# Scores of an image pair on row tiles, new orders for TensorE, ScalarE and VectorE, batch-norm columns in one table, small operations on GpSimd

**Trace summary.** One profiled execution on the slowest core, in us unless ns is written; L12 is line 12 of the kernel. 1 busy time (PEld: TensorE's weight loads), 2 busy tenths in 40 slices (PEclk: granted clock), 3 DMA queues, 4 the chain that ended last, 5 costly groups with the idle time before them and its releaser, 6 DMA issues.

```text
span 115.6 us, 2179 instructions
## 1 busy us (share of the span) xinstructions
PE 105.2 (91%) x804; PEld 64.1 (55%) x804; DVE 73.6 (64%) x190; ACT 55.9 (48%) x145; POOL 32.7 (28%) x38
## 2 busy tenths in 40 slices
PE   4989999899999998979988899999999999899960
PEld 1466957485968686746426379466632222367520
DVE  2057999987888868997895998882252513400382
ACT  2246975679697978684512102005283826200220
POOL 8993000808080830000000086893000020200000
PEclk9999999999999999999999999999999999999999
DMA  3990000000000000000000000000000000000005
GB/s 92 297 364 17 0 0 0 0 6 6 0 0 0 0 0 6 0 0 0 0 6 0 0 3 0 0 6 0 0 0 0 0 0 0 6 0 6 0 0 181
DMA packets 1593, 2.88 MB, mean 25 GB/s; under 512 B 176, under 2 KB 1200, under 8 KB 1584
## 3 DMA queue, kind: packets, MB, share of 16 engines
q1 hardware_dynamic: 1152, 2.08, 5.3%
q10 hardware_dynamic: 432, 0.67, 1.7%
HBM read 2.23 MB, written 0.52 MB: 24 GB/s over the span
## 4 chain that ended last, share of the span: by engine, by line
PE 65%; DVE 12%; ACT 11%; issue 6%; DMA 3%; ACTq 0%; DVEq 0%
PE bank L890 6%; PE quad L860 5%; PE bank L1061 5%; PE quad L1131 5%; PE quad L1036 4%; PE duo L1087 4%; ACT prob L418 4%; PE quad L1100 3%; PE bank L1111 3%; PE duo L981 3%; DMA p<-in_p 3%; PE duo L962 2%; PE duo L1131 2%; ACT probT L425 2%; DVE nmax L592 2%
## 5 line engine op out<-in xcount | busy, mean ns | idle before, releaser
L418 ACT ACTIVATE prob<-quad,nmax 128x256 f32<-128x256 f32 x32 | 14.9, 470 | 6.6 <-DVE nmax L592 6.1
L860 PE MATMUL quad<-kz,q 128*128 128x256 f32 x64 | 16.4, 383 | 0.3 <-ACT kz L407 0.3
L592 DVE TENSOR_REDUCE nmax<-quad 128x2 f32<-128x512 f32 x16 | 11.0, 690 | 5.1 <-PE quad L860 4.9
L860 PEld LDWEIGHTS quad<-kz,q 128*128 128x128 f32 x64 | 11.5, 190 | 2.1 <-issue 0.5
L374 POOL TENSOR_TENSOR avsum<-qkprod 128x384 f32<-128x384 f32 x4 | 4.0, 1000 | 26.0 <-DVE qkprod L729 26.0
L601 DVE TENSOR_SCALAR probn<-prob,rrec 128x256 f32<-128x256 f32 x32 | 9.9, 351 | 0.6
L1131 PE MATMUL quad<-pads,ctaps 32*32 32x512 f32 x144 | 9.2, 595 | 0.0
L1131 PE MATMUL bank<-pads,ctaps 32*32 32x512 f32 x72 | 9.2, 596 | 0.0
L1131 PE MATMUL duo<-pads,ctaps 32*32 32x512 f32 x72 | 8.8, 593 | 0.0
L357 POOL TENSOR_TENSOR grs<-gvar,minus_half 128x1 f32<-128x1 f32 x4 | 2.7, 682 | 20.6 <-DVE gvar L623 20.6
L890 PE MATMUL bank<-probT,v 128*64 128x256 f32 x56 | 7.6, 392 | 1.0 <-ACT probT L425 1.0
(11 more groups left out here) (171 smaller groups left out, 233.5 us busy)
## 6 DMA issues: line engine op xcount, KB each, us to landing
p<-in_p SPq DMA_DIRECT2D x1, 1010.0 KB, 7.2
xT<-in_xT SPq DMA_DIRECT2D x4, 128.0 KB, 4.1
p<-in_p ACTq DMA_DIRECT2D x1, 448.0 KB, 5.2
out_dram<-xT SPq DMA_DIRECT2D x1, 256.0 KB, 2.1
out_dram<-xT SPq DMA_DIRECT2D x2, 128.0 KB, 1.7
pv<-in_pv ACTq DMA_DIRECT2D x1, 128.0 KB, 3.4
p<-in_p ACTq DMA_DIRECT2D x1, 77.0 KB, 3.0
```

The source lines that it names most:

```text
L418: s.activation(prob[:, n % 3, b, :], S_BANK[n % 3][:, b * TOK:(b + 1) * TOK], ACT.Exp, bias=nmax[:, n, b:b + 1], accum_out=rsum[:, n, b:b ...
L592: v.tensor_reduce(nmax[:, n, :], S_BANK[n % 3].rearrange("p (b m) -> p b m", b=BLK), AX.X, ALU.max, negate=True).then_inc(max_ready, 1)
L860: ins = mm(S_BANK[n % 3][:, b * TOK:(b + 1) * TOK], q[:, b * 128:b * 128 + 128], k, start=True, stop=True)
```

**Timings so far.**

- median of 3 runs: 118.19 us (117.38 to 118.20)
- the profiled execution's own time: 117.42 us
- its span, first to last instruction: 115.6 us
- instructions: 2179
- granted TensorE clock: 1.00

**Reference program.**

```
L0: q, k = relu(x wq + bq), relu(x wk + bk)    (8 channels)     v = x wv + bv
    x = softmax(q k^T) v + x                   (per image, 256 x 256 scores)
L1: h = group_norm(x), 32 groups of 2 channels
    q, k, v = h Wq + bq, h Wk + bk, h Wv + bv  (64 channels)
    x = x + (softmax(q k^T / 8) v) Wo + bo     (per image, 256 x 256 scores)
L2: attention of 8 heads over 7 hexagonal neighbours, layer norm, MLP of 256, layer norm
L3: 1x1 conv to 128, batch norm, relu; 3x3 grouped conv (32 groups), batch norm, relu;
    1x1 conv to 64, + x, relu
```

**Change tried.**

1. **Scores of a pair.** `kz0` and `kz1` go, with their two memsets. Keys of a whole pair are written in one operation (L0 on DVE, L1 on ACT). `scores(p)` now takes a pair: the two images' matmuls use their own partitions of queries and keys alone (32 in L0, 64 in L1), alternate, and write to two banks. Four banks hold scores, so one bank is left for transposes, and `transposes(n)` waits for the copy of n - 1.
2. **Orders.** PE, ACT and DVE now run in rounds u of one pair. In round u, PE does transposes of pair u, `attend` of pair u - 1 and scores of pair u + 2; DVE does maxes of pair u + 1. The values' projection of L0 moves behind the first scores, and its second half to another bank.
3. **Small operations.** The batch-norm columns come in one table of 25 columns in `p2`, and nine instructions on GpSimd work out everything that stood in DVE's queue; they follow the fourth border.
4. `project2(2, 2)` and `project2(3, 2)` move ahead of `head_sums(2)`.

The core of the diff (renamed semaphores and the packing of inputs are left out):

```diff
-        S_BANK = bank[0:3]
-        T_BANK = bank[3:5]
+        S_BANK = bank[0:4]
+        T_BANK = bank[4]
...
-            g.memset(flat(kz0[:, :, :]), 0.0).then_inc(zeroed, 1)
-            g.memset(flat(kz1[:, :, :]), 0.0).then_inc(zeroed, 1)
...
+            g.tensor_scalar(bnr[:, :], bn["v"], EPS_BN, None, ALU.add).then_inc(pool_step, 1)
+            g.tensor_tensor(bnv[:, :], bn["b"], bn["m"], ALU.subtract).then_inc(pool_step, 1)
+            pool.wait_ge(pool_step, 5)
+            g.tensor_tensor(bnr[:, :], bnr[:, :], minus_half[:, :], ALU.pow).then_inc(pool_step, 1)
+            g.tensor_scalar(w1g[:, :], table["w1T"], col("L2_conv_g1"), None, ALU.mult)
+            g.tensor_scalar(centre_g[:, :], centre, col("L2_conv_g1"), None, ALU.mult)
+            g.tensor_tensor(b3f[:, :], col("L3_conv_b3"), col("L2_conv_beta2"), ALU.add).then_inc(affine_w, 1)
...
+            queries0(0)
+            exps(0)
+            exps(1)
+            exps(2)
+            queries0(1)
+            exps(3)
+            for u in range(ROUNDS):
+                copy_probT(2 * u)
+                if 0 < u < ROUNDS - 1:
+                    exps(2 * u + 2)
+                if 2 <= u < STEADY:
+                    keys_queries1(u - 2)
+                if u >= STEADY:
+                    keys_queries2(u - STEADY)
+                copy_probT(2 * u + 1)
+                if 0 < u < ROUNDS - 1:
+                    exps(2 * u + 3)
+                if 2 <= u < STEADY:
+                    values1(u - 2)
+                if u >= STEADY:
+                    values2(u - STEADY)
...
+            keys0(0)
+            maxes(0)
+            maxes(1)
+            maxes(2)
+            normalise(0)
+            keys0(1)
+            maxes(3)
+            normalise(1)
+            normalise(2)
+            values0(0)
+            for u in range(1, ROUNDS):
+                if u < ROUNDS - 1:
+                    maxes(2 * u + 2)
+                else:
+                    key_products(0, (0,))
+                normalise(2 * u + 1)
+                residual(u - 1)
+                if u <= PAIRS:
+                    stats(u - 1)
+                if u == 1:
+                    values0(1)
+                if u < ROUNDS - 1:
+                    maxes(2 * u + 3)
+                if u <= PAIRS:
+                    group_variance(u - 1)
+                if u < ROUNDS - 1:
+                    normalise(2 * u + 2)
+                if u == 1:
+                    prepared()
+                if u <= PAIRS:
+                    group_norm(u - 1)
...
+            def scores(p):
+                if p >= 2:
+                    pe.wait_ge(exp_done, BLK * (2 * p - 2))
...
+                    q, k, height, first = q1[:, p - PAIRS, :], k1[:, p - PAIRS, :], 64, 0
                 for b in range(BLK):
+                    for i in range(2):
+                        own = slice(first + height * i, first + height * i + height)
+                        ins = mm(S_BANK[2 * (p % 2) + i][:, b * TOK:(b + 1) * TOK], q[own, b * 128:b * 128 + 128],
+                                 k[own, :], start=True, stop=True)
...
+            project0(0)
+            scores(0)
+            scores(1)
+            project0(1)
+            project0_values(0)
+            transposes(0)
+            scores(2)
+            transposes(1)
+            scores(3)
...
             head_sums(1)
-            head_sums(2)
             project2(2, 2)
             project2(3, 2)
+            head_sums(2)
```

More of the change, by code:

```diff
@@ L109, in build @@
         c3 = table["c3"].rearrange("p (c m) -> p c m", c=CHUNKS)
-        bn2 = {name: table["bn2"][:, CHUNKS * k:CHUNKS * k + CHUNKS] for k, name in enumerate(TURNED)}
+        bn = {name: table["bn"][:, (1 + CHUNKS) * k:(1 + CHUNKS) * (k + 1)] for k, name in enumerate(BN_PARTS)}
         wvo1 = sb("wvo1", 128, 128)
@@ L262, in build @@
         NATT = 2 * IMAGES
-        QK2_SLOTS, V2_SLOTS = (13, 15), (14, 16)
-        L0_BANKS = (bank[6], bank[7], bank[5])
+        ROUNDS = NATT // 2
+        STEADY = 2 + PAIRS
+        L0_BANKS = (bank[6], bank[7])
+        V0_BANKS = (bank[5], bank[7])
         PREP_BANK = bank[5]
@@ L401, in queries0 @@
                 s.activation(q0[:, gr, :], qb[:, 0:TOK], ACT.Relu, bias=col("L0_conv_bq")).then_inc(q0_sb, 1)
-            def keys0(gr):
-                kb = L0_BANKS[1]
-                for n in range(2):
-                    h = slice(32 * n, 32 * n + 32)
-                    s.activation(kz0[h, 4 * gr + n, :], kb[h, 0:TOK], ACT.Relu,
-                                 bias=col("L0_conv_bk")[h]).then_inc(kz0_act, 1)
-            queries0(0)
-            keys0(0)
             def exps(n):
@@ L434, in keys_queries1 @@
                 act.wait_ge(qkv1_ps, 3 * j + 2)
-                for i in range(2):
-                    h = slice(64 * i, 64 * i + 64)
-                    s.activation(kz1[h, 2 * j + i, :], W_BANK[1][h, 0:TOK], ACT.Identity,
-                                 bias=col("L1_conv_bk")[h]).then_inc(k1_sb, 1)
+                s.activation(k1[:, j, :], W_BANK[1][:, 0:TOK], ACT.Identity, bias=col("L1_conv_bk"))\
+                    .then_inc(k1_sb, 1)
             def values1(j):
@@ L707, in shifted_scores @@
+            key_products(0, (1, 2))
+            key_products(1, (0,))
+            residual(ROUNDS - 1)
+            key_products(1, (1, 2))
             def shifted_scores(gr):
@@ L982, in exp_sums @@
                 ins.then_inc(hexsum_ps, 1)
-            for n in range(NATT):
-                if n < NATT:
-                    scores(n)
-                if n == 2:
-                    project0(1)
-                if n == 3:
-                    project0_values(1)
-                if n in (5, 7, 9, 11):
-                    group_stats((n - 5) // 2)
-                if n in (7, 9, 11, 13):
-                    project1_values((n - 7) // 2)
-                if n >= 2:
-                    transposes(n - 2)
-                if n == PREPARE:
-                    prepare()
-                if n >= 4 and n % 2 == 0:
-                    attend((n - 4) // 2)
-                if n in (6, 8, 10, 12):
-                    project1((n - 6) // 2)
-                if n in QK2_SLOTS:
-                    project2(QK2_SLOTS.index(n), 0)
-                    project2(QK2_SLOTS.index(n), 1)
-                if n == V2_SLOTS[0]:
-                    project2(0, 2)
-            transposes(NATT - 2)
-            project2(1, 2)
-            transposes(NATT - 1)
-            attend(NATT // 2 - 2)
-            attend(NATT // 2 - 1)
+            project0(0)
[7 more added lines that the diff above has]
+            scores(3)
+            for u in range(1, ROUNDS):
+                transposes(2 * u)
+                attend(u - 1)
+                if u == 1:
+                    project0_values(1)
+                if 2 <= u < STEADY:
+                    project1(u - 2)
+                if u >= STEADY:
+                    project2(u - STEADY, 0)
+                    project2(u - STEADY, 1)
+                transposes(2 * u + 1)
+                if u <= PAIRS:
+                    group_stats(u - 1)
+                if u == 1:
+                    prepare()
+                if 2 <= u < STEADY:
+                    project1_values(u - 2)
+                if u >= STEADY:
+                    project2(u - STEADY, 2)
+                if 2 <= u < STEADY:
+                    scores(u + 2)
+            attend(ROUNDS - 1)
             project2(2, 0)
@@ L1221, in packed_inputs @@
         part["vcol"][:, COL[name]] = np.concatenate([f[name], f[name]])
-    for name in VEC128:
-        part["vcol"][:, COL[name]] = f[name]
     for k in range(3):
```

177 lines of the change are left out of this document (49 added, 128 removed).

**After the run.**

| | before | changed |
|---|---|---|
| median | 117.78 us (117.17 to 118.20, 4 runs) | 114.00 us (113.36 to 114.58, 4 runs) |
| the profiled execution, and its span | 117.42, 115.6 us | 114.58, 112.7 us |
| granted TensorE clock of it | 1.00 | 0.97 |

The account below looks back on a forecast made before the run. Busy shares and the chain pointed at TensorE (91%), but VectorE's hT, held by GpSimd's fills, was to pace the changed rounds. -0.8 + 1.1 - 1.5 - 0.8 = -2.0 made 117.4 into 115.4; given 115.8, range 111.9 to 118.2.

Parts of the forecast that it names:

- Steady rounds: Three attention rounds between hT of pair 0 and pair 3: 6.27 us each against 5.90, 1.1 us lost.
- rival B: Attention rounds: the border fill doesn't hold hT, or only by 0.5; rounds 5.3 to 5.8, 113 to 114.4 us; chance 0.22.
- Start: From the kernel's start to hT of pair 0: 0.8 us won, between 0 and 1.6.
- A pair's scores in L1: Paired score matmuls on TensorE: 0.86 + 0.2 and 0.2 behind them, 1.26 against 1.72, a gain of 0.46 a pair.
- Rival C: Scores of two images don't run side by side on TensorE: 0.7 a pair, 2.4 us in all, 118.2; chance 0.11.
- rival F: Paired scores on TensorE cost 0.86 and nothing more: 0.4 less for four pairs, 114.2; chance 0.03.
- hT(3) to the last `attend`: End of the attention part, no fill in the way: 13.2 us becomes 11.5 to 11.7, 1.5 won.
- turn to L2: First exponential of L2 no longer waits for v of pair 2: 0.8 us won, between 0.3 and 1.0.
- Small operations: Nine GpSimd instructions behind the last fill can hold one VectorE scaling for up to 0.8 us; taken as nothing.
- Rival E: Attention rounds: the fill holds the second probn too; 1.1 us a round, four rounds, 120.2; chance 0.07.
- rival D: Attention rounds: TensorE's clock falls to half as it pauses while hT stands; 11 us more, 126; chance 0.03.
- Behind the reciprocal at 62.98: L2 from its first reciprocal to the end: the old order, so the gain stays; change 0.

Follow-up runs that it names:

- Scaling later: The changed kernel with two tiny VectorE reciprocals between gbi and hT of every pair, so hT starts later against the border fill: 116.21 us, ratio 0.9866.
- full rows: The changed kernel with scores taken over all 128 partitions instead of the image's own 32 or 64: 117.0 us, ratio 0.9924.
- the old kernel without fills: The kernel before with its four GpSimd border fills moved ahead of GpSimd's loop of the group norm: 118.45 us, ratio 1.0064.
- part 4 undone: The changed kernel with `head_sums(2)` ahead of the two projections of values again, as before: 113.69 us, ratio 0.9627.
- the rows later: The changed kernel with `batch_norm_rows` moved behind `out_sums(0)`: 115.22 us.
- the filler: The changed kernel with one 128x512 matmul of zeros in the midst of `prepare2`: 114.71 us.
- the pieces: The changed kernel with the thin matmuls of L2 in three pieces between wide ones: 117.61 us.

**Why the prediction was right or wrong.**

**Right in sign and size, by terms that partly cancelled.** 1.8 us lie between 115.8 and 114.0. The errors in the span: the start 0.7 too small, the rounds 2.5 too dear, and the fall of the clock, 2.3, not in the sum; together the 0.9 between the span forecast, 113.6, and the one measured, 112.7. The rest is that 115.8 was given for the sum's 115.4, and that the profiled execution took 0.6 more than the median. Without that fall its time would have been some 112.3, near the lower end of the range. So that the size came out is in good part luck: the rounds and the clock were missed by 2.5 and 2.3 in opposite directions.

**Steady rounds: the failed step.** The prediction said "hT had to wait for the fill anyway", and in the forecast kernel that hT stands until GpSimd's has ended. It put 2.70 from gvar's end to hT's end in both. Two things were wrong in it. First, in the earlier trace rows hT ends 0.15 behind the fill but lasts 0.42, its plain duration: it started so late, 1.64 behind the fill's start, that it would have ended there without a fill. Only the first pair's hT, 0.92, was. One row of four carried the step. Second, a fill holds hT in two bursts with a gap between. By taking nmax (0.69) from in front of hT, the change moved hT into the gap (0.84 to 0.85 behind the fill's start); from gvar's end to hT's end it was 1.91 instead of 2.70. "Scaling later" moved it out again and got 6.20 of the forecast 6.27, so the sum of the round was right for a case that didn't come about. What came is rival B, rounds of 5.3 to 5.8, with its mechanism: 5.42.

The Trainium skill, GPSIMD Engine Reference, section Key points, has GpSimd contend with VectorE's instructions in a 2-port mode or with two SBUF inputs. The traces agree in kind (probn, hT and gbi were held beside a fill; the reductions were not seen to be), though whether probn and hT run in such a mode no run here shows; and beyond it they show when, within one GpSimd instruction. The prediction's rule, "stands until GpSimd's has ended", was one half of that.

The other half of this term was TensorE's side. "In these rounds the gain is worth nothing but the vanished waits" held: full rows cost 0 to 0.2 a round. What I had not seen is that the old round was TensorE's, whatever the fill did: the old kernel without fills stayed at 5.90. Its waits for scores (0.40 + 0.46) are more than the 0.5 by which the round shrank.

**Start**: -0.8 taken; -1.53 measured in the first profile and -1.16 in the second. Whether the term was too small stays open. In six profiles with the same orders and fills (the changed kernel twice, part 4 undone, the rows later, the filler, the pieces) hT of pair 0 ends between 21.3 and 22.9, against 22.83 in the one profile of before, and the late ones are those in which the wide spacing of TensorE's passes lasted past 10 us. The forecast lies in the midst of that, and the bounds of 0 and 1.6 hold but for one profile, 0.05 outside. What was wrong in it is a price: a pair's scores were put at 1.06 and more, while the first two pairs together took 1.26 on four row tiles. It was taken from matmuls over 64 partitions, and L0's go over 32.

**A pair's scores in L1**: 1.05 with 0.2 behind it forecast; right. The chain of one round of the changed kernel:

```profile
30.33 1.06 PE quad L829 x8
31.40 0.60 PE bank L840 x4
```

The transposes take 0.60 behind scores instead of 0.44. Rival C (not side by side) and rival F (0.86 and nothing behind) are out.

**hT(3) to the last `attend`**, 11.5 forecast, 11.58 measured; **turn to L2**, -0.8 and -0.85, with part 4 alone worth 0.9 when undone. Both right, and both had been added up from durations of rows, step by step, with the waits of ScalarE among them.

**Small operations**: taken as nothing, with "up to 0.8" as the bound. w1g (39.93, 0.94) held two scalings, which took 1.04 instead of 0.62: 0.4, in one round.

**Rival E** (probn caught by the fill): it did not happen. The second probn started some 0.27 ahead of the fill in the three steady rounds, as before, and VectorE waited for nothing in them.

**TensorE's clock: rival D had it, in the wrong place.** It looked at the rounds, which stayed at 1.00 in this kernel's profiles. "Behind the reciprocal at 62.98 the order is the old one, so the gain stays to the end" is the sentence that failed: the order stayed, the clock did not. The trace of before had the same thin stretch (68.83 to 71.7) at 1.00, in one execution; that 24 of 56 others fell suggests that this was luck as much as order.

The Trainium skill, TensorE: Matmul & The Clock Gate, Part 1, puts the clock's fall down to gaps in TensorE's work and reports that one kernel starts with more or with fewer slow matmuls from run to run. The second agrees with the starts here, where the wide spacing ended near 4.9 in one profile and past 10 in others. The first is not what these rows show: from 60 to 66 TensorE was busy for 6.00 of 6.00, and the fall followed at 67.5.

What stays open is why the changed kernel falls in all ten of its measured executions and the one before in fewer than half. Where the thin stretch is whole, the fall comes within 0.7 us of its end and moves with it (at 72.0 with full rows, 69.5 with the scaling later), so it belongs to this part of the program. But spreading them, moving some, or taking `prepare2` out did not cure it, and a pause ahead of them looked like a cure once and was none. TensorE's pauses earlier in L2 and the total of narrow work there were not varied apart from each other, and what differs between executions of one kernel, as at the start, was not controlled.

**What to carry to other kernels.**

An instruction is held only if its row is longer than its plain duration; that it ends just behind another is no evidence. Compare all instances of it before one of them carries a term. Beside a GpSimd instruction the place within it can matter: 0.4 us of shift cost 0.8 a round here, and a filler on GpSimd belongs where VectorE runs nothing that it holds. And when work is saved ahead of a stretch of thin matmuls, look at the granted clock over many executions of both kernels: 2.3 of 5.3 us won went back there in one profile and 0.9 of 4.9 in the next, with no line of that stretch changed. The same goes for the start of a kernel: a single profile of each cannot price a step there to better than 1 us.

**What the runs showed of the hardware that was not expected.**

- A GpSimd operation of 648 elements (1.91 us) holds VectorE's scalings in two bursts, about 0 to 0.8 us and from 1.2 to 1.4 until its end, with a gap. Held: 0.35 became 0.55 to 0.88, hT 0.41 became 0.82 to 0.92. In the gap: 0.34 and 0.41. A one-column gbi was held in the first burst (0.22 became 0.41 to 0.52) and not in the second (0.22 from 39.84); gsc and the reductions in neither.
- Matmuls over 32 partitions on four row tiles: 16 passes of 256 columns in 1.26 us. Over 64 partitions on two: 8 passes in 1.06 to 1.13. Over 128: 8 passes in 1.73.
- In L2 the clock fell while TensorE was at work, and stayed at 0.50 for 3.4 us (67.5 to 71.0), 6.8 (66.4 to 73.2) and 10.2 (68.8 to 79.0).
- At the very start passes of 256 columns stand 0.43 apart instead of 0.22 though the clock's row reads 1.00, until 4.9 us in one profile and past 10 in others: 5.70 for the 16 passes of full rows that take 3.5 later, 2.20 for the 16 on row tiles that take 1.26.
